# Second attention: heads product moved behind the scores; third attention: transposes wait per bank

### Which function is being tuned?

```python
q = (xq @ Wq).reshape(B, N, HEADS, D_HEAD)
k = (xc @ Wk).reshape(B, S, HEADS, D_HEAD)
v = (xc @ Wv).reshape(B, S, HEADS, D_HEAD)
scores = jnp.einsum('bnhd,bshd->bhns', q, k) * scale
attn = jax.nn.softmax(scores, axis=-1)
out = jnp.einsum('bhns,bshd->bnhd', attn, v).reshape(B, N, HEADS * D_HEAD)
return out @ Wo + bo
```

### What does the change do?

In the steps of the second attention TensorE forms the heads of step w-4 behind the scores of step w instead of ahead of the transposes. On ScalarE the copy of the heads moves behind the copy of the transposed probabilities and the weights' rounding, and from step 4 on the exponentials of a step run ahead of its keys' copy. The output projection of the first batch entry is spread over five steps instead of two. In the third attention the transposes into each of two banks wait for that bank's own earlier copy, one by ScalarE and one by VectorE, instead of both for both. VectorE's stream is the same in both kernels.

```diff
--- before.py
+++ after.py
@@ -705,7 +705,7 @@
 V_STEP = {7: 6, 8: 7, 9: 8, 11: 9, 12: 10, 13: 11}
 V_BANK = [1, 3, 1, 2, 3, 0] + [2 * ((w + 1) % 2) + 1 for w in V_STEP]
 
-B_PROJECT = {9: (0, 0, 4), 12: (0, 4, 8), 14: (1, 0, 2), 15: (1, 2, 3), 16: (1, 3, 6), 17: (1, 6, 7), 18: (1, 7, 8)}
+B_PROJECT = {7: (0, 0, 2), 8: (0, 2, 4), 9: (0, 4, 5), 11: (0, 5, 7), 12: (0, 7, 8), 14: (1, 0, 2), 15: (1, 2, 3), 16: (1, 3, 6), 17: (1, 6, 7), 18: (1, 7, 8)}
 
 
 def b_tensor_keys(nc, pe, k, n):
@@ -1132,9 +1132,8 @@
     if w == 0:
         pe.wait_ge(k.pad3_set, 1)
         pe.wait_ge(k.d_v_out, NS * B)
-    pe.wait_ge(k.d_pt_act, w)
-    pe.wait_ge(k.d_pt_dve, w)
     for j in range(2):
+        pe.wait_ge((k.d_pt_act, k.d_pt_dve)[j], w)
         for s in range(NS):
             ins = nc.tensor.transpose(k.bank[4 + j][0:ST, s * N:(s + 1) * N], k.d_P[:, i % 2, 2 * half + j, ST * s:ST * (s + 1)],
                                       k.ident[0:N, 0:N])
@@ -1354,11 +1353,11 @@
     b_tensor_queries(nc, pe, k, 1)
     b_tensor_keys(nc, pe, k, AHEAD)
     for w in range(B_STEPS):
-        if 4 <= w < B_STEPS - 1:
-            b_tensor_heads(nc, pe, k, w - 4)
         if 3 <= w < B_STEPS - 1:
             b_tensor_turn(nc, pe, k, w - 3)
         b_tensor_scores(nc, pe, k, w)
+        if 4 <= w < B_STEPS - 1:
+            b_tensor_heads(nc, pe, k, w - 4)
         if 1 <= w < B_STEPS - AHEAD:
             b_tensor_keys(nc, pe, k, w + AHEAD)
         if w in V_STEP:
@@ -1503,24 +1502,25 @@
     between = {2: ["wo2a"], 3: ["wo2b"], 4: ["wk3", "wv3"], 5: ["wp0"], 6: ["wp1"], 7: ["wp2"], 8: ["wp3"], 9: ["wfa"],
                10: ["wfb"], 11: ["w1a"], 12: ["w1b"]}
     for w in range(B_STEPS):
-        if 4 <= w < B_STEPS - 1:
-            b_scalar_heads(nc, act, k, w - 4)
         if 3 <= w < B_STEPS - 1:
             b_scalar_turned(nc, act, k, w - 3)
         if 2 <= w < U - 1:
             b_scalar_queries(nc, act, k, w + 1)
         for weights in between.get(w - 1, ()):
             weight_hi(nc, act, k, weights)
+        if 4 <= w < B_STEPS - 1:
+            b_scalar_heads(nc, act, k, w - 4)
         if w == B_STEPS - 1:
             b_scalar_heads(nc, act, k, w - 3)
+        if w >= 4:
+            b_scalar_exps(nc, act, k, w)
         if w + AHEAD < B_STEPS:
             b_scalar_keys(nc, act, k, w + AHEAD)
         if w == 0:
             b_scalar_queries(nc, act, k, 2)
-        if w == max(V_STEP):
-            b_scalar_values(nc, act, k, V_STEP[w])
-        b_scalar_exps(nc, act, k, w)
-        if w in V_STEP and w != max(V_STEP):
+        if w < 4:
+            b_scalar_exps(nc, act, k, w)
+        if w in V_STEP:
             b_scalar_values(nc, act, k, V_STEP[w])
         if w == B_STEPS - 2:
             b_scalar_heads(nc, act, k, w - 3)
```

### What did one profiled run look like?

How to read it: one execution, slowest core, us unless ns; L and a number is a source line. 1 busy time by engine, 2 the same in 40 slices (tenths; PEclk the granted TensorE clock), 3 DMA queues, 4 the chain that set the end, 5 groups by cost and what they waited for, 6 DMA issues and landing times.

```text
span 213.8 us, 4700 instructions; the slowest of 8 cores (211.4 to 213.8 us)
## 1 busy us (share of the span) xinstructions
PE 201.4 (94%) x1746; PEld 168.2 (79%) x1746; DVE 139.3 (65%) x302; ACT 144.6 (68%) x403; POOL 76.6 (36%) x65
## 2 busy tenths in 40 slices
PE   6899998998999999999999999799999999989994
PEld 5899876876887878778787789699978666668993
DVE  1866568650558998975886776743358888596532
ACT  2646989927366988986885577444638989577661
POOL 2302649645740456644620152500049900011300
PEclk9999999999999999999999999999999999999998
DMA  4999999960300004000000730330122000000001
GB/s 76 301 313 324 289 345 325 300 221 0 98 3 0 0 0 167 34 3 0 0 3 2 273 124 5 80 65 0 35 62 51 3 0 3 2 5 0 3 0 43
DMA packets 5426, 19.01 MB, mean 89 GB/s; under 512 B 1134, under 2 KB 1708, under 8 KB 4252
## 3 DMA queue, kind: packets, MB, share of 16 engines
q1 hardware_dynamic: 5404, 18.72, 28.8%
HBM read 16.93 MB, written 0.23 MB: 80 GB/s over the span
## 4 chain that ended last, share of the span: by engine, by line
PE 75%; DVE 8%; ACT 7%; issue 6%; DMA 2%; POOL 1%; SPq 0%; DVEq 0%; POOLq 0%; ACTq 0%
PE banks L236 15%; PE banks L222 9%; PE banks L227 8%; PE banks L223 8%; PE banks L802 5%; PE banks L788 5%; PE banks L1139 4%; PE banks L774 4%; PE banks L1298 3%; PE banks L623 3%; PE banks L1124 2%; ACT a_probs L660 2%; DMA x_tokens<-in_x 2%; PE banks L1157 2%; DVE d_probsT L1261 2%
## 5 line engine op out<-in xcount | busy, mean ns | idle before, releaser
L866 ACT ACTIVATE b_probs<-banks,b_neg_max 112x375 f32<-112x375 f32 x32 | 18.1, 572 | 2.8 <-DVE b_neg_max L854 2.6
L276 POOL TENSOR_TENSOR ln_rstd<-ln_var_eps,minus_half 112x1 f32<-112x1 f32 (+1 forms) x7 | 4.3, 613 | 42.8 <-DVE ln_var_eps L262 42.8
L236 PE MATMUL banks<-ctxT,wk_hi 128*128 128x378 f32 x60 | 18.7, 366 | 0.3 <-ACT b_probs L866 0.3
L1242 ACT ACTIVATE d_probs<-banks,d_neg_max 112x375 f32<-112x375 f32 x32 | 18.1, 576 | 1.1 <-DVE d_neg_max L1230 1.1
L877 DVE TENSOR_SCALAR b_probs<-b_probs,b_rsums 112x375 f32<-112x375 f32 x32 | 17.2, 578 | 0.6
L236 PE MATMUL banks<-wv_hi,ctxT 128*126 128x512 f32 (+1 forms) x54 | 16.4, 364 | 0.0
L1298 PE MATMUL banks<-ident 128*128 128x128 f32 x80 | 14.5, 341 | 1.6 <-POOL ident L470 1.6
L1230 DVE TENSOR_REDUCE d_neg_max<-banks 112x2 f32<-112x750 f32 x16 | 14.9, 937 | 0.5 <-PE banks L1124 0.2
L854 DVE TENSOR_REDUCE b_neg_max<-banks 112x2 f32<-112x750 f32 x16 | 14.9, 932 | 0.3 <-PE banks L774 0.3
L1298 PEld LDWEIGHTS banks<-ident 128*128 128x128 f32 x80 | 13.2, 250 | 2.1 <-POOL ident L470 1.6
L826 ACT ACTIVATE b_k_hi<-banks 128x378 fp32r<-128x378 f32 x16 | 8.0, 500 | 9.9 <-PE banks L236 9.7
(11 more groups left out here) (174 smaller groups left out, 632.1 us busy)
## 6 DMA issues: line engine op xcount, KB each, us to landing
wp_raw<-in_wp SPq DMA_DIRECT2D x1, 2048.0 KB, 20.9
w_raw<-in_w SPq DMA_DIRECT2D x2, 1024.0 KB, 7.5
wk_raw<-in_wk SPq DMA_DIRECT2D x5, 256.0 KB, 6.7
wq_raw<-in_wq SPq DMA_DIRECT2D x4, 256.0 KB, 6.3
wv_raw<-in_wv SPq DMA_DIRECT2D x2, 512.0 KB, 9.2
wk_raw<-in_wk SPq DMA_DIRECT2D x1, 1024.0 KB, 14.9
wv_raw<-in_wv SPq DMA_DIRECT2D x1, 1024.0 KB, 18.2
wo<-in_wo SPq DMA_DIRECT2D x1, 1024.0 KB, 21.8
```

The source lines that it names most:

```text
L236: ins = nc.tensor.matmul(out, c if turned else w, w if turned else c, start=(i == 0), stop=(i == len(passes) - 1))
L866: nc.scalar.activation(k.b_P[:, 2 * (w % B_BUFS) + j, 0:S], k.bank[2 * p + j][0:N, 0:S], ACT.Exp, bias=k.b_nm[:, p, j:j + 1], accum_out=k. ...
L1242: nc.scalar.activation(k.d_P[:, i % 2, 2 * half + j, 0:S], k.bank[2 * half + j][0:N, 0:S], ACT.Exp, bias=k.d_nm[:, half, j:j + 1], accum_o ...
```

### How fast was the old version?

| what | value |
|---|---|
| median of 3 runs | 215.42 us (215.37 to 216.87) |
| profiled execution's own time | 215.86 us |
| its span (slowest core) | 213.8 us |
| PE / DVE / ACT busy | 94% / 65% / 68% of the span |
| PE busy from 100 to 110 us of the span | 9.99 of 10 us |
| keys' copy L826, mean of 16 | 500 ns |
| low part of the keys L831, mean of 16 | 549 ns |
| normalization L877, mean of 32 (two per step) | 578 ns |

### Faster or slower?

The kernel now needs 7.4% more time.

The changed kernel takes 231.31 us (median of 4 runs, 230.77 to 232.42) against 215.44 us: the ratio is 1.0744, with a 95% interval of 1.0712 to 1.0776. The forecast of a slower kernel held; its size, 225 us with a range of 220 to 230, was too small by 6 us.

The account below looks back on a forecast made before the run. The prediction took TensorE as the bound before and a loop through TensorE, ScalarE and VectorE after the change. Its sum was 215.4 + 11 (second attention) - 1 (third attention), about 225.4 us; forecast 225, range 220 to 230 us.

Parts of the forecast that it names:

- The bound and its loss: Second attention, middle steps: TensorE, the bound at 4.33 us a step, loses it as maxima wait for heads, scores for keys.
- The loop's length: Second attention, one step's scores to the next through TensorE, ScalarE and VectorE: 5.2 us, with handovers about 5.4.
- What TensorE's waiting does to its clock: Second attention: TensorE's work is less than the loop except in steps holding projection, so it waits; no clock term given.
- The third attention: Third attention: the transposes' wait of 1.3 us in all mostly goes, about 1 us of gain.
- The other side: Maxima and keys in time, TensorE still the bound: about 212.5 us; chance of faster by over 1% 0.05.
- The 0.2 us a step: Second attention, if TensorE stays the bound: fewer changes between heads' column-tiled product and full matmuls gain an estimated 0.2 us a step.

### Why was the prediction right in direction and too low?

**Main cause.** The kernel went from 215.4 to 231.3 us because the new order closes a loop through three engines in every middle step of the second attention: scores, heads' product, its copy, its low part, maxima, exponentials, keys' copy, keys' low part, next scores. VectorE's stream was not changed with TensorE's: the heads' low part still stands ahead of the maxima, while the heads are now formed behind the scores. A turn takes 5.3 us where TensorE alone needed 4.33 us a step on average. On top of it TensorE's clock fell to about half behind some of its waits, which cost 5.1 us at least: with extra matmuls in four of the waits the clock stayed full behind them and the kernel took 226.2 us. With only VectorE's maxima moved ahead of the heads' low part, the kernel took 218.9 us: with this link open 12.4 of the 16 us are gone, the clock's part included. With only the keys' copy moved back ahead of the exponentials, it took 219.3 us. The kernel with both links undone was not run.

**The bound and its loss: right.** The prediction said that TensorE was the bound and that maxima would wait for the heads and scores for the keys' split. The trace after shows TensorE waiting 9.0 us for the keys' low part, 7 times. The steps that hold projection were excepted in the prediction, as TensorE's work would fill them; at full clock they waited too, 0.33 us behind step 8 and 0.69 behind step 9. "PSUM — Partial Sum Buffer" of the Trainium skill (Engine vs sequencer instructions) calls the queues of ScalarE and VectorE strict FIFO; the trace agrees, as the maxima started 2.0 us behind their scores, right after the heads' low part.

**The loop's length: right.** 5.2 us a turn from durations, 5.4 with handovers, were forecast; 5.32 us were measured in step 9, and 5.2 to 5.5 us in the others at full clock. For the ten steps that the loop fills the prediction put "some 11 us"; its own terms, nine steps at 5.4 us and one at 5 less ten at 4.33, give 10.3. With TensorE's longest waits filled by extra matmuls, so that the loop ran at full clock, these ten steps took 53.97 us against 43.39 before, 10.6 us more. The first of them was longer than forecast, 6.05 us.

**What TensorE's waiting does to its clock: the step that failed.** The prediction said that TensorE's own work is less than the loop, "so it waits", and took the waiting as a cost of time alone: the matmuls after a wait were priced at the rows of a TensorE that never paused, and the sum has no term for the clock. In the changed kernel the granted clock fell to about half (0.50 to 0.65) in stretches behind waits of 1.55 to 2.39 us; one step's keys and values then took 3.8 us, where they took 2.2 us before. With 31 extra matmuls in four of the waits the clock stayed full in the steps behind them, and the kernel took 226.2 us instead of 231.3. So the fall costs 5.1 us at least, as one fall was left behind a wait that was not filled; the sum of 225.4 us was 5.9 too low.

**The third attention: mis-sized.** About 1 us of gain was forecast of 1.3 us of waiting. With that part of the change alone the kernel took 214.9 us against 215.3, 0.4 us by the medians and within the uncertainty. The path moved to ScalarE's exponentials, which end almost as late: a pair of steps there took 3.40 us where it took 3.41 to 3.47 before.

**The other side, 212.5 us with maxima and keys in time: did not come.** The maxima and the keys were not in time. Even with the maxima ahead, the changed order of TensorE and ScalarE stayed 3.6 us slower than the kernel before. In the second attention the loss is in steps 4 to 6, 15.1 us against 11.5, where the exponentials ahead of the keys' copy still close a shorter loop through VectorE; steps 7 to 13 took 31.8 us against 31.9. The 0.2 us a step that TensorE's order itself was to give is nearly borne out: in six later steps of that kernel TensorE was busy for 27.11 us where the same products took 28.04 before, 0.16 us a step. That this comes from fewer changes between column-tiled and full products is not shown, and the whole time with both links undone was not measured.

### What carries over to other kernels?

When one engine's stream is reordered, follow one item through every engine's stream once, in written order, from the result back to the buffer that it frees: a loop that closes has a length that can be added up from the rows, and here the sum was right within 0.1 us. Move the consumer in the other streams along with its producer. When the sum says that TensorE will wait in each step, price the matmuls behind the waits at the lower clock as well, or fill the waits, and take the slowest core: in each of the four runs of the changed kernel it was the core, or one of two, with the lowest mean clock, 0.963 to 0.970. An order can also be good on one engine and lose by the others: TensorE's was.

### What did the hardware show that was not expected?

On the slowest core the clock fell behind waits that were short, 1.55, 2.39 and 2.08 us, two of them in stretches where TensorE was busy for three fifths of the time (3.06 of 5.00 us, 3.15 of 5.20). Behind two other waits on this core, of 1.29 and 1.52 us, it stayed at 1.00. It did not fall in the same places on all cores: core 5 kept 1.00 from 74 to 98 us through waits of 1.55, 1.55 and 2.40 us, while core 3, the slowest, fell twice in that stretch. So the cores' spans of this kernel are less even, 223.3 to 228.7 us, than those of the kernel before, whose TensorE hardly pauses, 211.4 to 213.8.
